# Causal attention on eight cores: V products and sums of P as 32-column tiles, by pairs of steps

### What does this kernel compute?

```python
xn = layernorm(x)                          # x: 2 x 8192 x 1024, float32
Q, K = rope(xn @ Wq + bq, xn @ Wk + bk); V = xn @ Wv + bv     # 16 heads of 64
attn = softmax(where(causal, -inf, Q @ K.T) / sqrt(64))
s = (attn @ V) @ Wo + bo
h = layernorm(gelu(xn @ ternary(W_fc).T))  # 4096 wide
g = silu(h @ ternary(W_proj).T)
x = x + s * g
```

### What does the change do?

Attention goes by periods of up to two steps of a unit. In a period TensorE issues the scores of the first step, the quota of other matmuls, the scores of the second step, and then the V products and the sums of P of the period two before. The V product of a step is now four 32-column tiles, each with its own 32 columns of V (two for each head), written to four partition groups of one bank (cv). The sums of P are products with 32 columns of ones, one tile for each head and step; those of the two steps of a period go to four partition groups of a second bank (cs). V is loaded without the room for ones, in one transfer of 256 KB, not two, and there are five slots for K and V, not four. At the end of a unit VectorE has to bring together the sums of even and odd steps (four copies between partition groups and an addition) ahead of the reciprocals. Quotas, masks and the steps of the gate are dealt out by periods as well.

```diff
-NSLOT = 4
-VW = 192
+NSLOT = 5
-LAG = 3
+PERIODS = []
+ENDP = []
+for u in range(32):
+    for n in range(G0[u], G0[u + 1], 2):
+        PERIODS.append((n, min(n + 2, G0[u + 1])))
+    ENDP.append(len(PERIODS) - 1)
+NPER = len(PERIODS)
...
-J0, J1, J2 = 24, G0[16] + LAG + 12, NSTEP - 4
+J0, J1, J2 = 14, ENDP[15] + 8, NPER - 2
 def deal(total, j0, j1):
-    at = [(j - LAG, STEPS[j - LAG][0]) for j in range(j0, j1)]
-    weight = [0 if u and n == G0[u] + 1 else 3 if u and n == G0[u] else 1 for n, u in at]
+    weight = [4 if j - 3 in ENDP else 2 for j in range(j0, j1)]
...
             for kc, q0, off, width in pieces:
                 i = LB[u] + kc // 8
-                c = VW * (8 * (i % NSLOT) + kc % 8)
-                for h in range(2):
-                    mm = e.matmul(cv[h][:, q0:q0 + width], Vr[:, c + 64 * h:c + 64 * h + 128],
-                                  P[:, 512 * h + off:512 * h + off + width], start=first, stop=last, skip_group_check=True)
-            mm.then_inc(s_pv, 1)
+                v0_ = 1024 * (i % NSLOT) + 128 * (kc % 8)
+                for c in range(0, 128, 32):
+                    h = c // 64
+                    e.matmul(cv[c:c + 32, q0:q0 + width], Vr[:, v0_ + c:v0_ + c + 32],
+                             P[:, 512 * h + off:512 * h + off + width], start=first, stop=last, tile_position=(0, c),
+                             skip_group_check=True)
+
+        def add_up(steps):
+            for n in steps:
+                u, q, s, pieces, w, dg = STEPS[n]
+                i = n - G0[u]
+                P = Pb[n % NP]
+                for p, (kc, q0, off, width) in enumerate(pieces):
+                    for h in range(2):
+                        c = 64 * h + 32 * (i % 2)
+                        mm = e.matmul(cs[c:c + 32, q0:q0 + width], ones_b[:, 0:32],
+                                      P[:, 512 * h + off:512 * h + off + width], start=(i < 2 and p == 0),
+                                      stop=(n + 2 >= G0[u + 1] and p == len(pieces) - 1), tile_position=(0, c),
+                                      skip_group_check=True)
+                mm.then_inc(s_pv, 1)
...
-        for j in range(NSTEP + LAG):
-            if j < NSTEP:
-                scores(j)
-            for n in WEIGH[j]:
-                weigh(n)
-            for _ in range(QUOTA[j]):
-                next(work)
+        for j in range(NPER + 2):
+            if j < NPER:
+                for i, n in enumerate(range(*PERIODS[j])):
+                    if i:
+                        for _ in range(QUOTA[j]):
+                            next(work)
+                    scores(n)
+            if j >= 2:
+                for n in range(*PERIODS[j - 2]):
+                    weigh(n)
+                add_up(range(*PERIODS[j - 2]))
...
         def unit_copy(u):
...
-            e.tensor_copy(out=ua[:], in_=cv[0][:])
-            e.tensor_copy(out=ub[:], in_=cv[1][:]).then_inc(s_ue, 1)
+            e.tensor_copy(out=cx[:], in_=cv[:])
+            e.tensor_copy(out=ua[:], in_=cs[:]).then_inc(s_ue, 1)
...
+                for a in range(0, 128, 32):
+                    b = a ^ 32
+                    e.tensor_copy(out=ub[a:a + 32, c0:], in_=ua[b:b + 32, c0:]).then_inc(s_nr, 1)
...
+                e.tensor_add(ua[:, c0:], ua[:, c0:], ub[:, c0:]).then_inc(s_nr, 1)
```

More of the change, by code:

```diff
@@ L58 @@
         LOAD_END[LB[u] + kc // 8] = n + 1
[L62 to L67, removed]
+COPY_AT = {ENDP[u] + 2: u for u in range(32)}
+NORM_AT = {ENDP[u] + 2 + k: (u, k) for u in range(32) for k in range(4)}
 BLOCKS = [("F", k) for k in range(8)]
@@ L85, in deal @@
     return [total * b // run[-1] - total * a // run[-1] for a, b in zip(run, run[1:])]
-QUOTA = [0] * J0 + deal(256, J0, J1) + deal(sum(SIZE) - 256, J1, J2) + [0] * (NSTEP + LAG - J2)
+QUOTA = [0] * J0 + deal(256, J0, J1) + deal(sum(SIZE) - 256, J1, J2) + [0] * (NPER - J2)
 PER_OF = [j for j, m in enumerate(QUOTA) for _ in range(m)]
@@ L94 @@
     END[block] = PER_OF[done - 1]
-READ_AT, GATE_AT, TANH_AT, GMUL_AT, OUT_AT, OMUL_AT, FIN_AT = {}, {}, {}, {}, {}, {}, {}
+READ_AT, GATE_AT, TANH_AT, GMUL_AT, OUT_AT, FIN_AT = {}, {}, {}, {}, {}, {}
 for (kind, k), j in END.items():
@@ L98 @@
         READ_AT[j] = k
-        GATE_AT[j + 2] = k
-        TANH_AT[j + 5] = k
-        GMUL_AT[j + 7] = k
-    else:
[L103 to L106, removed]
+        GATE_AT[j + 1] = k
+        TANH_AT[j + 3] = k
+        GMUL_AT[j + 4] = k
+    else:
+        OUT_AT.setdefault(j, []).append(k)
+        FIN_AT.setdefault(j + 1, []).append(k)
+assert len(READ_AT) == 32 and sum(map(len, OUT_AT.values())) == 24
 def build():
@@ L191, in build @@
                 [(f"Pb{i}", [128, 1024], BF16) for i in range(NP)]
-                + [("ua", [128, 512], F32), ("rs", [128, 512], F32), ("hcol0", [128, HCN * 128], BF16),
+                + [("ua", [128, 512], F32), ("cx", [128, 512], F32), ("hcol0", [128, HCN * 128], BF16),
                    ("hcol1", [128, HCN * 128], BF16), ("acc0", [128, D], F32), ("acc1", [128, D], F32),
@@ L196, in build @@
     Pb = [R1[f"Pb{i}"] for i in range(NP)]
-    ua, rs, hcol, acc0, acc1, th = R1["ua"], R1["rs"], [R1["hcol0"], R1["hcol1"]], R1["acc0"], R1["acc1"], [R1["th0"], R1["th1"]]
+    ua, cx, hcol, acc0, acc1, th = R1["ua"], R1["cx"], [R1["hcol0"], R1["hcol1"]], R1["acc0"], R1["acc1"], [R1["th0"], R1["th1"]]
     R2 = region(32 * 1024,
                 [("Wk_sb", [128, 8 * D], BF16), ("Wv_sb", [128, 8 * D], BF16)],
-                [("Kr", [128, NSLOT * 1024], BF16), ("Vr", [128, NSLOT * 8 * VW], BF16), ("hw0", [128, OWN], BF16), ("hw1", [128, OWN], BF16),
+                [("Kr", [128, NSLOT * 1024], BF16), ("Vr", [128, NSLOT * 1024], BF16), ("hw0", [128, OWN], BF16), ("hw1", [128, OWN], BF16),
                  ("ub", [128, 512], F32)])
@@ L289, in build @@
     s_pv = S("pv")
-    s_one = S("ones_beside_v")
     s_ue = S("unit_copied")
@@ L327, in build @@
     hst = [psS[0][:, 0:512], psS[0][:, 512:1024], psS[1][:, 0:512], psS[1][:, 512:1024]]
-    cv = [pb[0], pb[1]]
+    cv, cs = pb[0], pb[1]
     side = [pb[2], pb[3]]
-    tail_banks = [(side[0][:], side[1][:])] + [(b[:, 0:512], b[:, 512:1024]) for b in psS] + [(cv[0][:], cv[1][:])]
+    tail_banks = [(side[0][:], side[1][:])] + [(b[:, 0:512], b[:, 512:1024]) for b in psS] + [(cv[:], cs[:])]
     xoT3 = xoT[:].rearrange("p (f t) -> p f t", f=8)
@@ L422, in load_kv @@
                         in_=K_dram[q, :, 1024 * r:1024 * (r + 1)]).then_inc(q_kv[k], 16)
-            for h in range(2):
-                e.dma_start(out=bass.AP(Vr, 8 * VW * k + 128 * h, [[NSLOT * 8 * VW, 128], [VW, 8], [1, 64]]),
-                            in_=V_dram[q, :, 1024 * r:1024 * (r + 1)].rearrange("p (c h d) -> h p c d", c=8, h=2)[h]
-                            ).then_inc(q_kv[k], 16)
+            e.dma_start(out=Vr[:, 1024 * k:1024 * (k + 1)],
+                        in_=V_dram[q, :, 1024 * r:1024 * (r + 1)]).then_inc(q_kv[k], 16)
         load_wf(0)
@@ L483, in gpsimd_program @@
         q_over(e)
-        e.wait_ge(s_v, 4 * NG)
-        e.memset(bass.AP(Vr, 64, [[NSLOT * 8 * VW, 128], [VW, NSLOT * 8], [1, 64]]), 1.0).then_inc(s_one, 1)
         def load_wp(hc):
@@ L708, in scores @@
                 if LOAD_FIRST[i] == n:
-                    e.wait_ge(q_kv[i % NSLOT], 48 * (i // NSLOT + 1))
+                    e.wait_ge(q_kv[i % NSLOT], 32 * (i // NSLOT + 1))
                 k0 = 1024 * (i % NSLOT) + 128 * (kc % 8)
@@ L727, in weigh @@
                 e.wait_ge(s_ue, u)
-            if n == 0:
-                e.wait_ge(s_one, 1)
             P = Pb[n % NP]
@@ L774, in side_work @@
                     if k % 8 == 0:
-                        e.wait_ge(s_nr, 15 * (16 if tc < 8 else 24))
+                        e.wait_ge(s_nr, 17 * (16 if tc < 8 else 24))
                     yield from out_projection(tc, half, side[half][:], range(8))
         work = side_work()
-        for j in range(NSTEP + LAG):
-            if j < NSTEP:
-                scores(j)
-            for n in WEIGH[j]:
-                weigh(n)
-            for _ in range(QUOTA[j]):
-                next(work)
-            if 6 <= j < 22:
-                spread_column_sums(j - 6)
+        for j in range(NPER + 2):
[9 more added lines that the diff above has]
+                add_up(range(*PERIODS[j - 2]))
+            if j < NPER and PERIODS[j][1] - PERIODS[j][0] == 1:
+                for _ in range(QUOTA[j]):
+                    next(work)
+            if 3 <= j < 11:
+                spread_column_sums(2 * j - 6)
+                spread_column_sums(2 * j - 5)
         e.wait_ge(s_gi, 32)
@@ L795, in tensor_program @@
                     pass
-        e.wait_ge(s_nr, 15 * 32)
+        e.wait_ge(s_nr, 17 * 32)
         for tc in range(12, 16):
@@ L917, in scalar_program @@
         e.wait_ge(s_bd, 4)
[L918 to L930, removed]
+        for j in range(NPER):
+            for n in range(*PERIODS[j]):
+                u, q, s, pieces, w, dg = STEPS[n]
```

(76 more changed lines are left out.)

### Where does the old version spend its time?

The page is one execution under the profiler, slowest core; times in us unless marked ns, Lnnn a source line. Parts: engine busy times, 40 slices in busy tenths (PEclk is TensorE's granted clock), DMA queues, the critical chain, the costliest instruction groups (busy, mean ns, idle before and its releaser), DMA issues.

```text
span 2147.7 us, 35610 instructions; the slowest of 8 cores (2131.6 to 2147.7 us)
## 1 busy us (share of the span) xinstructions
PE 2034.7 (95%) x10980; PEld 788.3 (37%) x10980; DVE 1008.3 (47%) x1987; ACT 1578.4 (73%) x1768; POOL 121.9 (6%) x182
## 2 busy tenths in 40 slices
PE   2989999999979999989999999999999999999996
PEld 1444444444434444443333333333333233333232
DVE  2565665665567777635464533233331232221224
ACT  1545555555324555569999999999999999999993
POOL 1011001001000000000000000000000000000000
PEclk9999999999999999979999999999999999999998
DMA  9796777776435555464454454444443543444331
GB/s 209 220 249 217 240 238 225 247 227 195 133 79 176 187 196 192 161 138 89 100 109 99 87 111 98 94 94 108 97 96 84 109 99 77 104 106 89 79 89 59
DMA packets 459236, 300.96 MB, mean 140 GB/s; under 512 B 342576, under 2 KB 395824, under 8 KB 456496
## 3 DMA queue, kind: packets, MB, share of 16 engines
q1 hardware_dynamic: 428848, 205.88, 38.4%
q0 software_dynamic: 30208, 92.81, 15.4%
HBM read 248.30 MB, written 58.72 MB: 143 GB/s over the span
## 4 chain that ended last, share of the span: by engine, by line
PE 79%; DMA 7%; DVE 5%; ACT 4%; issue 4%; SPq 1%; DVEq 0%; ACTq 0%; POOLq 0%; POOL 0%
PE pb L735 25%; PE psS L711 15%; PE pb L675 10%; PE pb L765 10%; PE pb L583 6%; PE psS L555 5%; DMA gt<-WfT 3%; PE pb L749 2%; ACT Pb L923 2%; PE psS L646 1%; PE psS L571 1%; DMA gt<-WpT 1%; DVE bst L942 1%; DMA masks<-mask 1%; PE psS L540 1%
## 5 line engine op out<-in xcount | busy, mean ns | idle before, releaser
L923 ACT ACTIVATE Pb<-psS,bias 128x1024 bf16<-128x1024 f32 (+1 forms) x1056 | 1119.7, 1101 | 56.0 <-PE psS L713 50.7
L735 PE MATMUL pb<-Pb,Vr 128*128 128x512 bf16 (+14 forms) x2560 | 630.7, 344 | 1.6 <-DVE Pb L1218 0.8
L711 PE MATMUL psS<-Q_sb,Kr 64*128 64x512 bf16 (+11 forms) x1280 | 407.8, 347 | 16.5 <-DMA Vr<-V_dram 8.9
L713 PE MATMUL psS<-Q_sb,Kr 64*128 64x512 bf16 (+11 forms) x1280 | 408.3, 347 | 0.0
L765 PE MATMUL pb<-Tp,hcol 128*128 128x512 fp8e4 x1024 | 358.4, 382 | 0.0
L735 PEld LDWEIGHTS pb<-Pb,Vr 128*128 128x128 bf16 x2560 | 167.1, 97 | 265.1 <-issue 224.6
L711 PEld LDWEIGHTS psS<-Q_sb,Kr 64*128 64x128 bf16 x1280 | 102.1, 93 | 425.7 <-issue 423.3
L555 PE MATMUL psS<-xnT,Wk_sb 128*128 128x512 bf16 x1024 | 233.8, 382 | 25.2 <-DMA masks<-mask 24.6
L1218 DVE TENSOR_TENSOR Pb<-Pb,masks 128x128 bf16<-128x128 bf16 (+1 forms) x288 | 61.4, 215 | 375.9 <-ACT Pb L923 375.0
L583 PE MATMUL pb<-Wv_sb,xnT 128*128 128x512 bf16 x1024 | 232.8, 381 | 0.0
L675 PE MATMUL pb<-xoT,wft 128*128 128x512 bf16 x1024 | 228.3, 382 | 3.0 <-DVE wft L1014 3.0
(11 more groups left out here) (126 smaller groups left out, 1684.6 us busy)
## 6 DMA issues: line engine op xcount, KB each, us to landing
Kr<-K_dram SPq DMA_DIRECT2D x160, 256.0 KB, 3.0
Vr<-V_dram SPq DMA_DIRECT2D x320, 128.0 KB, 3.7
xt<-x_kv SPq DMA_DIRECT2D x64, 512.0 KB, 6.6
tab<-tabk SPq DMA_DIRECT2D x16, 1024.0 KB, 7.5
gt<-WfT POOLq DMA_DIRECT2D x32, 512.0 KB, 7.8
K_dram<-kr SPq DMA_DIRECT2D x64, 256.0 KB, 4.1
V_dram<-Vst SPq DMA_DIRECT2D x32, 512.0 KB, 7.5
gt<-WpT POOLq DMA_DIRECT2D x32, 512.0 KB, 6.9
```

The lines of the kernel that those rows point to most:

```text
L711: e.matmul(b[:, off:off + width], Kr[0:64, k0:k0 + 128], Q_sb[0:64, qc + q0:qc + q0 + width], start=True, stop=True, skip_group_check=True)
L713: mm = e.matmul(b[:, 512 + off:512 + off + width], Kr[64:128, k0:k0 + 128], Q_sb[64:128, qc + q0:qc + q0 + width], start=True, stop=True, ...
L735: mm = e.matmul(cv[h][:, q0:q0 + width], Vr[:, c + 64 * h:c + 64 * h + 128], P[:, 512 * h + off:512 * h + off + width], start=first, stop= ...
L923: e.activation(out=Pb[n % NP][:].rearrange("p (h t) -> p h t", h=2)[:, :, 0:w], in_=psS[n % 2][:].rearrange("p (h t) -> p h t", h=2)[:, :, ...
```

### What were the times without the change?

| | before |
|---|---|
| time, median of 3 (lowest to highest) | 2143.37 us (2140.39 to 2150.54) |
| profiled execution: time / span of the slowest core | 2150.45 us / 2147.7 us |
| TensorE matmul busy | 2034.7 us, 95% of the span |
| ScalarE busy | 1578.4 us, 73% |
| VectorE busy | 1008.3 us, 47% |
| ScalarE busy, 1000 to 2100 us (sum of six stretches) | 1053.9 us of 1100 us |
| granted TensorE clock, mean of the cores | 0.981 to 0.988 |

### Faster or slower?

New time over old: 0.966, so faster.

| | before | after |
|---|---|---|
| time, median | 2143.09 us | 2072.31 us |
| ratio, 95% interval | | 0.966 (0.963 to 0.969) |
| profiled execution: time / span of the slowest core | 2150.45 / 2147.7 us | 2070.80 / 2069.3 us |
| ScalarE, exponentials: busy, and idle before them | 1119.7 us, 56.0 us | 1067.3 us, 33.8 us |
| matmul busy | 2034.7 us, 95% | 1939.6 us, 94% |

The change made the kernel 71 us faster, where 30 us were forecast. The granted clock stayed as it was (0.981 to 0.989 by core).

A forecast was written before the change was run, and what follows sets the result against it. The prediction took ScalarE's exponentials to bound attention, TensorE hardly quicker, so only idle gaps could be won. Of about 45 us of gaps it expected 30 us back, from 2143.09 us to 2113 us, range 2096 to 2160 us.

The forecast's parts named there:

- the direction: Whole kernel: faster by over 0.5% at 0.70, within 0.5% at 0.16, slower by over 0.5% at 0.14.
- TensorE's saving: Attention: V products and sums of two steps take three rounds of 0.22 us and a 0.1 us switch, about 0.76 us.
- the pace: Attention stage, about 1000 to 2100 us: ScalarE's exponentials set the pace, with TensorE hardly quicker.
- the size: Whole kernel: 30 us won out of about 45 us of gaps, giving 2113 us.
- TensorE's side of the sum: Two attention steps: scores 0.64 us, V products and sums about 0.76, side matmuls about 0.6; 2.0 us against 2.14 of exponentials.
- ScalarE's 1.07 us per exponential: Attention, over 600 us: 568.1 us busy on 532 exponentials, 1.07 us each, which the change leaves untouched.
- some 45 us of gaps: ScalarE idle before exponentials, 24.6 us in 600 us, about 4%; carried to 1100 us, about 45 us.
- the 1.10 us a step: TensorE's attention step before the change, with 1.15 side matmuls: 1.10 us, just above an exponential, so gaps open.
- The reservations: Attention: sums of two-piece diagonal steps overlap less, and VectorE has more to do at unit ends; only 30 us won.
- The rival: Attention: four tiles run two at a time, six rounds, two steps 2.7 us, about 2390 us; slower by over 0.5%: 0.14.

### Why the prediction had the direction and TensorE's saving right and the pace and the size wrong

The prediction was 2113 us, 2096 to 2160 us; the measured 2072.31 us lies below that range.

**TensorE's side of the sum was right.** It put two steps after the change at 2.0 us, if four 32-column tiles run side by side. They do (eight V tiles in 0.44 us, four sum tiles in 0.32 us with the change of shape), and two steps took 1.95 us with two side matmuls (those of the feed-forward part and the output projection that are dealt out between the scores) and 2.16 us with three.

**The step that failed is ScalarE's 1.07 us per exponential, and with it the claim that ScalarE set the pace before, so that only its idle gaps could be won.** The prediction divided busy time by count (568.1 us by 532), took the result as what ScalarE needs, and expected 30 us out of some 45 us of gaps. But exponentials back to back overlap in the records: one is 1.11 us long, and the next may start 1.00 us after it. When scores came every 1.08 us, the record of one still covered the wait for the next, and the trace called it busy. The trace before already held the better number. The row of 532 exponentials gives 1105 ns for one, 587.9 us for all, more than the 568.1 us of busy time: the records overlap. And most groups had starts 1.08 us apart, TensorE's step with one side matmul, where a group after a tanh, whose scores lay ready, had them 1.00 us apart. So TensorE, at the 1.10 us a step that the prediction itself had worked out, set the pace. Over the whole page 1056 exponentials 1.00 us apart would be 1056 us, and 1119.7 us were shown busy: beside the gaps, some 64 us lay within reach. Of the gain, 22 us came out of idle time before exponentials (56.0 to 33.8 us), less than the 30 us forecast for it, and 52 us out of time shown as busy (1119.7 to 1067.3 us), for which nothing was forecast.

The Trainium skill, "ScalarE: Activation LUTs", section "What ACT_TABLE_LOAD costs", states that back-to-back activations overlap by about 93 ns. The trace agrees: 1.11 us long and 1.00 us apart is an overlap of about 0.1 us.

**The main cause is TensorE time, not the order.** TensorE's step, about 1.10 us with its 1.15 side matmuls, set the pace before. The V products and sums of two steps took four rounds of about 0.21 us (a round is one full-width matmul, or four 32-column tiles side by side); the change makes them three. Three runs show that this is the gain. With one V product, 0.21 us, left out in every second step of the kernel before, and nothing else changed, it ran in 0.9657 (0.9629 to 0.9685) of its time, as the change itself (0.966). With the changed kernel's sums put on two tiles, so that they take a fourth round again, the ratio was 1.0006 (0.9984 to 1.0028). With the new order alone and V products as before it was 1.0035 (1.0012 to 1.0058). The last one also shows that the order of side matmuls between the scores brought nothing that can be measured while TensorE sets the pace, and the run with the sums on two tiles shows the same of the order, the single V transfer and the fifth slot taken together.

**The pace then passed to ScalarE, but only just.** In two groups of 7 and 29 exponentials of the changed kernel they start 1.00 and 1.015 us apart on average. With exponentials of 448 columns for each head, not 512, the changed kernel took 2049.44 us in a single execution, 23 us less, and was held by TensorE's two steps again.

**The reservations**, for which the prediction held back 15 of the 45 us, were that diagonal steps overlap less and that VectorE has more to do. The runs do not show that they cost anything. ScalarE and the others in two stretches, before and then after, and then the first stretch of the kernel before with V products left out (busy us and, in brackets, instructions, of PE, PEld, DVE, ACT and POOL; then clock, DMA share, GB/s):

```profile
1000.00:1200.00 200.00, 193.15 (x1195) 69.37 (x1195) 110.04 (x301) 189.65 (x187) 5.09 (x3) 0.99 0.51 102
1400.00:1600.00 200.00, 199.86 (x1073) 64.52 (x1071) 59.78 (x143) 191.47 (x183) 6.64 (x8) 1.00 0.44 94
```

```profile
1000.00:1200.00 200.00, 187.03 (x2290) 65.59 (x2286) 121.04 (x327) 189.30 (x194) 5.09 (x3) 0.99 0.38 102
1400.00:1600.00 200.00, 196.57 (x1985) 60.55 (x1983) 66.10 (x148) 195.23 (x197) 8.36 (x9) 1.00 0.36 104
```

```profile
1000.00:1200.00 200.00, 189.63 (x1112) 64.14 (x1113) 110.17 (x301) 191.51 (x195) 5.09 (x3) 0.98 0.51 104
```

ScalarE got 7 more instructions into the early stretch (187 to 194) and 14 more into the later one (183 to 197). But the kernel before with V products left out, which has neither the separate sums nor the added VectorE work, got 195 into the early stretch, one more than the changed kernel. So the smaller gain there is hardly due to the reservations; what holds the early stretch was not tried.

**The rival**, four tiles running only two at a time and 2390 us, did not happen: the changed kernel's V tiles start a round of four every 0.22 us (eight within 0.44 us).

### What carries over to other kernels?

Busy time over count is not what an engine needs for one instruction: where records of neighbours overlap, take the closest start-to-start distance in a stretch where the inputs lay ready, and compare it with the producer's step. If the usual distance equals the producer's step, the engine is waiting although it shows no gap. And before a change is credited to its order or layout, take the same time out of the old kernel by other means: here that alone gave the whole gain.

### What did the runs show of the hardware that was not expected?

Column tiles of TensorE keep their own places in line. When, in the changed kernel, sums for two tiles were issued between the V products of two steps, TensorE did not wait with the following products until a blocked tile came free: two sums and two V tiles of the next step started within 0.01 us of each other, and twelve tile matmuls took three rounds (0.76 us) in either order. The rows do not name tiles: that the two V tiles that started were those whose tiles the sums left free follows from the program. Putting four sums of two steps on two tiles cost the fourth round, 0.21 us. The Trainium skill, "TensorEngine Tiling (Array Packing)", section "Key Properties", states that tiles operate independently and that different ones can execute in parallel; the trace agrees, also for a matmul that is behind a blocked one in the program.
